# A conditioned two-layer block on one core: the first steps of layer 0 in another order, and one sum on ScalarE

## The diff under test

It touches only the first steps of layer 0, and no arithmetic but the engine of one sum.

- SP: piece 0 of the up weight is issued in step 0, ahead of tile 0's two loads; pieces 1 to 3 follow in step 1.
- ACT: the copy of piece 0 moves to step 0, ahead of tile 0's `xs`; the vectors' weights (384 KB) and `out_b` are issued behind the copy of piece 3; tile 0's first gelu moves behind tile 1's `xs` and square; the sum of the down weight is now an Abs with accumulation on ACT (`down_sum_act`, its output goes to `down_q`, which the quantising passes overwrite later), behind tile 0's second gelu.
- DVE: piece 0's rest ahead of `scale_dve`; the sum over the down weight is gone; the three quantising passes stand behind the second product h of tile 1 instead of ahead of it.
- PE: in step 3 the second half of tile 2's up product and then the vectors stand ahead of the first down product; in step 4 there are no vectors.

```diff
--- before.py
+++ after.py
@@ -306,7 +306,7 @@
                 act.dma_start(x1_dram[m // T, m % T, :, :], x1t[:, m % T, :]).then_inc(x1_stored[m % T], 16)
                 nc.scalar.activation(square_junk2[:], x1t[:, m % T, :], ACT.Square, accum_out=ss2[:]) \
                     .then_inc(square2_done, 1)
-            if live(n, UP):
+            if live(n, UP) and n > 1:
                 act_gelu(0)
             if live(n, 0):
                 b = n // T
@@ -321,6 +321,8 @@
                 act.wait_ge(ms_done, credited(ms_done, n))
                 nc.scalar.activation(square_junk[:], xt[:, n % (T + 1), :], ACT.Square, accum_out=ss[:]) \
                     .then_inc(square_done, 1)
+            if n == 1:
+                act_gelu(0)
             if live(n, STORE):
                 m = n - STORE
                 b = m // T
@@ -335,6 +337,8 @@
                 last.then_inc(xa_done, 1)
             if live(n, UP):
                 act_gelu(1)
+            if n == 1:
+                down_sum_act(act)
             if live(n, STORE):
                 m = n - STORE
                 act.wait_ge(xa_done, credited(xa_done, m + 1))
@@ -383,6 +387,10 @@
                 up_value(0)
             if n == 2:
                 mean_pe(pe)
+            if n == 3:
+                up_gate(1)
+                up_value(1)
+                vectors_pe(pe)
             if live(n, DOWN):
                 m = n - DOWN
                 pe.wait_ge(q_turned[m % 2], (m // 2 + 1) * 16)
@@ -400,7 +408,7 @@
                 for k in range(KD):
                     last = nc.tensor.transpose(xn_bank[:, k * P:(k + 1) * P], xn[:, k * P:(k + 1) * P], ident[:])
                 last.then_inc(xn_transposed, 1)
-            if live(n, UP):
+            if live(n, UP) and n != 3:
                 up_gate(1)
                 up_value(1)
 
@@ -426,11 +434,8 @@
                     .then_inc(h_done, 1)
             if live(n, UP):
                 gate(0)
-            if n == 1:
-                down_sum_dve(dve)
             if n == 2:
                 down_mean_dve(dve)
-                down_quantised_dve(dve)
             if live(n, DOWN):
                 m = n - DOWN
                 nc.vector.tensor_tensor(dequant[:, m % 2:m % 2 + 1], clipped[:, m % 4:m % 4 + 1], wdeq[:], ALU.mult) \
@@ -449,6 +454,8 @@
             if live(n, UP):
                 m = n - UP
                 gate(1)
+                if n == 2:
+                    down_quantised_dve(dve)
 
                 dve.wait_ge(h_done, credited(h_done, 2 * m + 2))
                 nc.vector.tensor_reduce(amax[:, 0:1], h[:], AX.X, ALU.max, apply_absolute_value=True) \
@@ -476,9 +483,10 @@
                 nc.vector.tensor_scalar(h_q[:, m % 2, :], h[:], ROUND, QMAX, ALU.subtract, ALU.min) \
                     .then_inc(quantised, 1)
 
-        def load_up_sp(sp):
+        def load_up_sp(sp, pieces):
             src = up_wT.rearrange("(k p) n -> p k n", p=P)
-            for i, cols in enumerate(CHUNKS):
+            for i in pieces:
+                cols = CHUNKS[i]
                 sp.dma_start(up_st[:, :, cols], src[:, :, cols]).then_inc(up_loaded[i], 16)
 
         def load_down_sp(sp):
@@ -504,6 +512,8 @@
         def load_small_act(act):
             act.dma_start(cond_sb[:], condT).then_inc(scale_loaded, 16)
             act.dma_start(vec_w[:, 0, :], vec_wT[:, 0, :]).then_inc(scale_loaded, 16)
+
+        def load_vectors_act(act):
             act.dma_start(vec_w[:, 1:7, :], vec_wT[:, 1:7, :]).then_inc(small_loaded, 16)
             act.dma_start(outb_sb[:], out_b.partition_broadcast(B)).then_inc(small_loaded, 16)
 
@@ -635,10 +645,11 @@
             nc.vector.tensor_tensor(up_w[1][:, :, cols], up_st[:, :, cols], up_w[0][:, :, cols].bitcast(f32),
                                     ALU.subtract).then_inc(up_low, 1)
 
-        def down_sum_dve(dve):
-            dve.wait_ge(down_loaded, 16)
-            nc.vector.tensor_reduce(absum[:], down_st[:], AX.XY, ALU.add, apply_absolute_value=True) \
-                .then_inc(down_steps, 1)
+
+        def down_sum_act(act):
+            act.wait_ge(down_loaded, 16)
+            nc.scalar.activation(down_q[:].rearrange("p k n -> p (k n)"), down_st[:].rearrange("p k n -> p (k n)"), ACT.Abs,
+                                 accum_out=absum[:]).then_inc(down_steps, 1)
 
         def down_mean_dve(dve):
             dve.wait_ge(mean_summed, 1)
@@ -692,8 +703,10 @@
         STACK_SP = [(0, half, r) for half in range(2) for r in range(ROWS // HD)] + [(1, half, 0) for half in range(2)]
 
         def before_sp(sp, n):
-            if n == 1:
-                load_up_sp(sp)
+            if n == 0:
+                load_up_sp(sp, (0,))
+            elif n == 1:
+                load_up_sp(sp, (1, 2, 3))
             elif n == 2:
                 load_down_sp(sp)
                 load_late_sp(sp, (0, 1, 2, 3))
@@ -723,9 +736,11 @@
         def before_act(act, n):
             if n == 0:
                 load_small_act(act)
+                up_high_act(act, 0)
             elif n == 1:
-                for i in range(len(CHUNKS)):
+                for i in range(1, len(CHUNKS)):
                     up_high_act(act, i)
+                load_vectors_act(act)
             for i in pieces_at(n):
                 late_high_act(act, i)
             for c in range(2):
@@ -758,8 +773,6 @@
         def before_pe(pe, n):
             if n == 0:
                 scale_pe(pe)
-            elif n == 4:
-                vectors_pe(pe)
             for w in range(2):
                 if n == QK_AT[w]:
                     pe.wait_ge(par_ready, 2)
@@ -784,9 +797,10 @@
 
         def before_dve(dve, n):
             if n == 0:
+                up_low_dve(dve, 0)
                 scale_dve(dve)
             elif n == 1:
-                for i in range(len(CHUNKS)):
+                for i in range(1, len(CHUNKS)):
                     up_low_dve(dve, i)
             elif n == STORE:
                 vectors_dve(dve)
```

## What the kernel has to compute

```python
scale = cond @ norm_w.T + 1.0
ms = jnp.mean(x * x, axis=-1, keepdims=True)
h = x * (scale[:, None, :] * jax.lax.rsqrt(ms + EPS))
u = h @ up_w.T                         # 256 -> 2 x 1024
val, gate = jnp.split(u, 2, axis=-1)
h = val * jax.nn.gelu(gate, approximate=False)
hq = act_quant(h)                      # rounded, 127 levels from the row's maximum
wq = weight_quant(down_w)              # to -1, 0, 1 by the mean of abs(down_w)
x = x + hq @ wq.T
...
# layer 1: norm with gamma and beta from cond, attention (16 heads), SwiGLU of width 1024
```

## The kernel as it stood

| | us |
|---|---|
| median of 3 runs | 984.03 |
| lowest, highest | 983.14, 985.39 |
| profiled execution, own time | 985.22 |
| its span in the trace | 983.4 |

### Its profile

The page is one execution under the profiler, slowest core; times in us unless marked ns, Lnnn a source line. Parts: engine busy times, 40 slices in busy tenths (PEclk is TensorE's granted clock), DMA queues, the critical chain, the costliest instruction groups (busy, mean ns, idle before and its releaser), DMA issues.

```text
span 983.4 us, 15648 instructions
## 1 busy us (share of the span) xinstructions
PE 958.4 (97%) x5401; PEld 601.8 (61%) x5401; DVE 725.1 (74%) x1216; ACT 551.6 (56%) x1159; POOL 274.3 (28%) x262
## 2 busy tenths in 40 slices
PE   5899999999799999999999999999999999999998
PEld 4677777777544555655665566556556655655587
DVE  5888888899688777678677767866876777677353
ACT  5366545454466656465556647554764665466632
POOL 1266523222101132222313222231322133134242
PEclk9999999999999999999999999999999999999999
DMA  9545456533430122133022302302230212020000
GB/s 283 148 112 136 112 148 152 126 97 87 124 120 3 65 82 43 41 102 71 2 87 55 72 12 94 95 14 70 72 72 6 83 48 58 31 89 7 1 28 23
DMA packets 93742, 75.45 MB, mean 77 GB/s; under 512 B 44880, under 2 KB 79768, under 8 KB 93664
## 3 DMA queue, kind: packets, MB, share of 16 engines
q1 hardware_dynamic: 81952, 61.92, 23.3%
q10 hardware_dynamic: 11712, 12.53, 5.1%
HBM read 27.73 MB, written 12.61 MB: 41 GB/s over the span
## 4 chain that ended last, share of the span: by engine, by line
PE 90%; DVE 5%; issue 2%; DMA 2%; ACT 1%; POOL 0%; SPq 0%; ACTq 0%; DVEq 0%; POOLq 0%
PE bank L1263 20%; PE bank L370 14%; PE bank L1038 13%; PE bank L1019 12%; PE bank L1307 9%; PE raw_pair L949 5%; PE bank L856 4%; PE bank L915 3%; PE bank L1101 2%; PE bank L393 2%; DVE amax L454 2%; PE bank L1411 1%; DVE h L424 1%; PE bank L401 1%; DMA up_st<-up_wT 1%
## 5 line engine op out<-in xcount | busy, mean ns | idle before, releaser
L1027 ACT ACTIVATE probs<-bank 128x512 f32<-128x512 f32 x512 | 277.7, 597 | 171.4 <-PE bank L1019 171.4
L982 DVE TENSOR_REDUCE rowmax<-raw_pair 128x2 f32<-128x1024 f32 x225 | 275.1, 1223 | 114.1 <-PE raw_pair L949 113.1
L370 PE MATMUL bank<-up_w,xs_part 128*128 128x512 f32 x768 | 193.3, 404 | 6.4 <-issue 3.9
L1019 PE MATMUL bank<-q_stack,k_stack 50*128 50x512 f32 x480 | 174.6, 448 | 0.0
L370 PEld LDWEIGHTS bank<-up_w,xs_part 128*128 128x128 f32 x768 | 143.0, 191 | 41.5 <-issue 6.9
L949 PE MATMUL raw_pair<-k_stack,q_stack 48*128 48x512 f32 x440 | 156.2, 447 | 0.4 <-DVE rowmax L982 0.3
L1293 POOL TENSOR_TENSOR hid<-scratch,hid 128x512 fp32r<-128x512 f32 x64 | 82.7, 1292 | 198.4 <-ACT hid L1289 198.4
L1038 PE MATMUL bank<-probs,v_ext 128*17 128x512 f32 x1024 | 134.7, 598 | 0.5
L1019 PEld LDWEIGHTS bank<-q_stack,k_stack 50*128 50x128 f32 x480 | 70.9, 185 | 76.3 <-issue 46.0
L1307 PEld LDWEIGHTS bank<-out_w,hid 128*128 128x128 f32 x672 | 81.6, 188 | 30.0 <-issue 30.0
L1307 PE MATMUL bank<-out_w,hid 128*128 128x256 f32 x672 | 92.2, 287 | 0.0
(11 more groups left out here) (194 smaller groups left out, 1369.2 us busy)
## 6 DMA issues: line engine op xcount, KB each, us to landing
q_stack<-split SPq DMA_DIRECT2D x48, 128.0 KB, 3.0
q_stack<-hid SPq DMA_DIRECT2D x42, 128.0 KB, 2.9
k_stack<-hid SPq DMA_DIRECT2D x42, 128.0 KB, 2.9
xk<-xT SPq DMA_DIRECT2D x32, 128.0 KB, 2.9
xt<-x_tok SPq DMA_DIRECT2D x32, 128.0 KB, 2.8
x_spill<-x1t ACTq DMA_DIRECT2D x32, 128.0 KB, 2.6
xa_spill<-xa ACTq DMA_DIRECT2D x32, 128.0 KB, 2.3
x_in<-xa_spill SPq DMA_DIRECT2D x8, 512.0 KB, 5.4
```

Source lines behind the costliest of these rows:

```text
L370: last = nc.tensor.matmul(bank[j][:], xs_part[a][:, m % 2, k, :], up_w[w][:, k, col + j * W:col + (j + 1) * W], start=(i == 0), stop=(i == ...
L982: nc.vector.reduce_max(rowmax[:, e:e + RAWS + 1:RAWS], raw_pair[:], AX.X).then_inc(raw_read, 1)
L1019: nc.tensor.matmul(score_bank[c % 3][:], k_rows[rows, slot, kt * P:(kt + 1) * P], q_rows[rows, slot, :], start=True, stop=True).then_inc(s ...
L1027: nc.scalar.activation(probs[:, (kt % 2) * J + j, :], score_bank[c % 3][:], ACT.Exp).then_inc(exp_done, 1)
```

## Forecast, written ahead of the run

PE's chain was taken as the bound, with room only in the first 50 us. Gains of 1.7 (tile 2's start) and 1.4 (step 3) make 3.1: 985.22 becomes 982.1, at the median 980.9; range 979.0 to 983.6.

## Measured

New time over old: 0.9958, so close to no change.

| | before | changed |
|---|---|---|
| median of 5 runs, us | 984.12 | 980.57 |
| lowest, highest | 983.14, 985.61 | 978.45, 982.03 |
| span of the profiled execution | 983.4 | 980.2 |

The ratio of changed to before is 0.9958, with a 95% interval of 0.9947 to 0.9969: faster, by 0.42% (4.1 us) by the ratio and by 3.55 us by the medians. The profiled executions are the longer ones of their kernels here (985.22 and 982.03); by their spans the gain is 3.2.

What follows compares the result with a forecast made beforehand.

Steps and rivals of the forecast that it cites:

- The whole: Whole kernel: tile 3 starts 3.1 us earlier and that reaches the end, for a time of 980.9.
- Start: First microseconds: piece 0 of the up weight lands at 4.7, PE starts at about 9.15 instead of 10.09.
- Tiles 0 and 1: PE's first two tiles: tile 1's matmuls end between 22.5 and 23.9; moving the sum to ACT costs 0.
- Cost 0, cover: the wait for x: Sum of the down weight on ACT: 2.1 to 2.3 long, free because ACT waits for tile 2's x anyway.
- Tile 2: Start of tile 2 on PE: x still lands at 22.4, PE starts at 24.3 instead of 26.01, gain 1.7.
- rival A: Tile 2's x lands up to 1.2 earlier, giving 979.9, or 979.1 at PE's cap; chance 0.13.
- Step 3: PE from tile 2's start to tile 3's: 9.4 instead of 10.8, gain 1.4, of which 1.11 is the gap.
- Tile 3 at 33.7: Start of tile 3's up product on PE: 33.7 instead of 36.81, 3.1 earlier.
- Rival B: PE's clock doesn't fall to half behind the vectors, saving 1.73, for 979.2; chance 0.12.
- one fall in one run: The prediction's reading of the kernel before's granted clock: its rows show one fall in one run, costing 1.73.
- Rivals C and D: C: half the gain only, 982.6, chance 0.21. D: down weight late and ACT stops, slower, up to 986.5, chance 0.06.
- D: ACT's sum waits for a late down weight, holding up tile 1's gelu and tile 2's `xs`; 986.5 at worst, chance 0.06.

Runs made afterwards that it cites:

- e3: The changed kernel with the up weight's piece 0 back behind tile 0's x; 980.87 us, ratio 0.9968 to the kernel before.
- e4: The changed kernel with the down weight's sum back on DVE; 980.53 us, ratio 0.9956 to the kernel before.
- e5: The changed kernel with piece 0 back behind tile 0's x and the sum back on DVE; 980.89 us, ratio 0.9961 to the kernel before.
- e12: The changed kernel run again unaltered; its executions at clock 0.998 have spans of 978.0 us, those below 979.1.
- e2: The changed kernel with PE's old order (down product between tile 2's halves, vectors in step 4); 982.88 us, ratio 0.9984 to the kernel before.
- e6: The changed kernel with DVE's three quantising passes back ahead of tile 1's second h; 980.27 us, ratio 0.9963 to the kernel before.
- e1: The kernel before with only the change's PE order; 983.19 us, ratio 0.9993 to the kernel before, an interval that includes no change.
- e9: The changed kernel with the vectors' ten matmul instructions in three pieces; mean span 978.5 us at clock 0.998.
- e10: The changed kernel with tile 2's loads early and the vectors' matmuls in three pieces; 0.3 us under e12.
- e11: The changed kernel with eight gamma and beta matmul instructions replaced by one of 64 columns (wrong numbers); median 0.7 us under e12.
- e7: The changed kernel with tile 2's two loads of x issued right behind the down weight's; 980.9 us, ratio 0.9967 to the kernel before.

## Afterwards

### Why the prediction came out as it did

- **The whole.** 980.9 was said, 980.57 measured; a gain of 3.1 against 3.55 in the medians and 3.7 to 4.0 at equal clock. That the number came so near is in part luck. In the profile tile 3 was only 2.0 earlier instead of 3.1; 0.7 came back in its own matmuls, which met less of the fall, and 0.5 behind 247 us, of which the sum had nothing.
- **Start.** Said: piece 0 at 4.7, PE from 9.15; it was 5.12 and 9.44, and, as said, this was free (e3: 980.87).
- **Tiles 0 and 1.** Said: PE ready between 22.5 and 23.9; it was 22.77. The sum on ACT was put at 2.1 to 2.3 and took 1.91 + 0.20. "Cost 0, cover: the wait for x" holds (3.60 of wait). But a sum left on DVE costs nothing either (e4), where the prediction put tile 2's old start of 26.01 down to the sum and tile 0's quantising on DVE. DVE's work on tile 0 was what tile 2 waited for, as said; but it now begins 1.8 to 2.4 earlier (first h at 16.09 here, at 15.54 in e5, at 17.93 before), and the sum only fills time that DVE would spend waiting for x.
- **Tile 2.** Said: x at 22.4, PE from 24.3; in the profile 22.69 and 24.63. Here the size was off for most profiled executions: with the same transfers issued, `xs` starts at 21.29 in e12, 21.44 in e2, 21.11 in e3, 21.03 in e4, and tile 2 at about 23.4; only e6 is late again, with 23.27. I took the one landing of the kernel before for a fixed one. This is most of rival A, up to 1.2 earlier, to which I gave 0.13; its end, capped by PE, is what e12 shows, tile 2 following the mean's matmul without a gap (36 matmuls in the row at 20.61).
- **Step 3.** The gap of 1.11 went, as said; the transposing transfer landed at 29.3 (8.2 after an issue at 21.13), 0.2 later than the 29.10 that it was not to pass, and well ahead of its use. DVE's cast for tile 3 was put at 32.6 and came at 32.56, by two misses that cancel: the first h was at 23.93 instead of 23.65, and from it to the cast were 8.63 instead of 8.92.
- **Tile 3 at 33.7** is the step that missed: 34.81 on the chain. 0.3 is x, 0.2 the four groups (5.85 for 5.62), and 0.5 the down product, which I let take 1.0 at full clock and which took 1.50: the fall came just behind the vectors in both profiles, and the down product now stands there. Tile 3's twelve matmuls take 3.86 instead of the 4.54 that I kept, so this comes back at once. The cost of the fall was right, its place wrong.
- **Rival B**, no fall, 0.12: that was no either-or. By the mean clocks about half of the executions have one fall fewer, before (13 of 22 at 0.998) and after (5 of 10). And "one fall in one run" was a misreading: the trace of the kernel before has a second one from 262.6, which its mean of 0.996 already told. The Trainium skill, TensorE: Matmul & The Clock Gate, Part 1, says that what sets the gate runs free of the kernel's start; the traces agree in so far as the fall meets the same code in different places, on the down product in the changed kernel (33.6) and inside the vectors' last matmuls in its repetition e12 (31.8).
- **Rivals C and D** did not come. D's mechanism, ACT waiting for `down_st`, shows nowhere: the sum follows gelu without a wait.
- **What I had not seen** is that the gains of tile 2 and of PE's order hang on each other; I summed 1.7 and 1.4. Alone the rest gives 1.4 to 1.9 (e2) and PE's order 0.8 to 1.0 (e1), at equal clock. I did work out the coupling before those runs, and 983.3 was said for both, but in the prediction the sum stands as if the terms were free of each other.

### What to carry to other kernels

Between engines that run in fixed orders, two waits in a row on one path cover each other: taking one away moves part of its time into the next, and both together pay more than the two alone. So follow the path past the removed wait until an engine is busy without a gap, and price the pair. A piece of work may be free because another engine is late anyway (the vectors ahead of the down product, the sum on either engine); before moving such work, ask what it will stand in front of. Where one kernel's executions come in groups, compare within a group: the medians here say 3.6, the groups 3.7 and 4.0. A mean clock counts the falls of an execution; where they are, only a trace tells.

### What was unexpected in the hardware

- TensorE's granted clock fell to 0.50 at the end of, or up to 0.5 us behind, 2.83 us of small matmuls in one piece (64 rows; sixteen of 8 columns, four of 256) in eight traces, though PE is shown busy through all of them; in e1, e2 and e6 the same piece met no fall. In none of the fifteen executions of e9, e10 and e11, where they stand in three pieces or are one matmul and four, does the mean clock leave room for a fall beside the late one. All five executions of e7 and all six of e3 have more than one fall by their mean clocks; why is open.
- Every trace has a fall at 246 to 266 us, at the start of layer 1, in the kernels without the fall at the vectors too.
- The same transfer, behind the same list of transfers, let `xs` start at 21.29 in one execution of the changed kernel and at 22.69 in another.
- A transposing transfer issued 3.8 us earlier (21.13 instead of 24.91) landed 0.2 later (29.3 for 29.1).
